# The second expert weights loaded as 96 rows per expert instead of 88

**Profile.** The page is one execution under the profiler, slowest core; times in us unless marked ns, Lnnn a source line. Parts: engine busy times, 40 slices in busy tenths (PEclk is TensorE's granted clock), DMA queues, the critical chain, the costliest instruction groups (busy, mean ns, idle before and its releaser), DMA issues.

```text
span 764.5 us, 15811 instructions
## 1 busy us (share of the span) xinstructions
PE 619.0 (81%) x4135; PEld 469.8 (61%) x4135; DVE 471.2 (62%) x1416; ACT 197.6 (26%) x417; POOL 350.7 (46%) x381
## 2 busy tenths in 40 slices
PE   2999988987976541099999999999999989988881
PEld 2455655654654330087788888788888878855541
DVE  2349488668466662079965666556666656626886
ACT  2246755653553220021111111111111111110000
POOL 0024223668688877334444444444454444422333
PEclk9999999999876765589999999999999999999996
DMA  8006920121222226868889889999999988743652
GB/s 292 0 1 175 286 78 26 46 92 51 78 92 100 78 100 206 257 194 255 248 251 283 259 273 280 273 271 288 279 284 276 268 228 218 197 163 123 213 196 75
DMA packets 94180, 140.47 MB, mean 184 GB/s; under 512 B 14656, under 2 KB 69677, under 8 KB 94144
## 3 DMA queue, kind: packets, MB, share of 16 engines
q1 hardware_dynamic: 56512, 90.83, 39.5%
q10 hardware_dynamic: 25344, 23.65, 10.9%
q0 software_dynamic: 12288, 25.56, 9.7%
HBM read 103.70 MB, written 44.65 MB: 194 GB/s over the span
## 4 chain that ended last, share of the span: by engine, by line
PE 45%; DVE 19%; DMA 14%; issue 9%; POOL 5%; ACTq 4%; ACT 3%; POOLq 0%; SPq 0%; DVEq 0%
DMA xg<-expert_inputs 12%; PE PS L786 10%; PE PS L797 7%; DVE acc L1509 4%; POOL expert_inputs L1559 4%; ACTq L1044 4%; PE PS L500 3%; PE PS L775 3%; PE PS L839 3%; PE PS L847 2%; PE PS L634 2%; PE PS L657 2%; PE PS L521 2%; PE PS L512 2%; PE PS L522 1%
## 5 line engine op out<-in xcount | busy, mean ns | idle before, releaser
L1583 POOL DMA_INDIRECT choice_rows<-yb,dest x160 | 160.5, 1003 | 202.9 <-DVE yb L1435 187.3
L786 PE MATMUL PS<-xgT,w1b 128*88 128x128 f32 x1280 | 169.5, 276 | 4.9 <-DVE xgT L1416 4.8
L797 PE MATMUL PS<-w2b,hx 88*128 88x256 f32 x640 | 164.3, 379 | 0.0
L786 PEld LDWEIGHTS PS<-xgT,w1b 128*88 128x88 f32 x1280 | 148.2, 158 | 10.4 <-DVE xgT L1416 8.2
L1040 ACT ACTIVATE hx<-PS 88x256 f32<-88x256 f32 x160 | 60.8, 380 | 285.7 <-PE PS L786 219.3
L1559 POOL DMA_INDIRECT expert_inputs<-h,slot_i x96 | 105.7, 1101 | 26.6 <-issue 25.2
L797 PEld LDWEIGHTS PS<-w2b,hx 88*128 88x128 f32 x640 | 108.7, 190 | 8.8
L1435 DVE COPY yb<-PS 128x256 f32<-128x256 f32 x160 | 67.8, 424 | 74.3 <-PE PS L797 69.3
L775 PE MATMUL PS<-cs,xg 128*128 128x128 f32 x320 | 63.7, 281 | 51.3 <-DMA xg<-expert_inputs 51.1
L1416 DVE COPY xgT<-PS 128x256 f32<-128x256 f32 x160 | 66.8, 417 | 54.5 <-PE PS L775 51.3
L775 PEld LDWEIGHTS PS<-cs,xg 128*128 128x128 f32 x320 | 43.4, 143 | 75.0 <-issue 31.8
(11 more groups left out here) (162 smaller groups left out, 750.7 us busy)
## 6 DMA issues: line engine op xcount, KB each, us to landing
w1b<-w_t SPq DMA_DIRECT2D x160, 176.0 KB, 4.3
w2b<-w_t SPq DMA_DIRECT2D x160, 176.0 KB
xg<-expert_inputs ACTq DMA_DIRECT2D x160, 131.5 KB, 5.2
yg<-choice_rows SPq DMA_DIRECT2D x16, 768.0 KB, 4.4
expert_inputs<-zero_rows SPq DMA_DIRECT2D x8, 1052.0 KB, 15.2
mod_row<-modulation_rows SPq DMA_DIRECT2D x8, 512.0 KB, 4.2
choice_rows<-yb,dest POOLq DMA_INDIRECT x160
out<-acc ACTq DMA_DIRECT2D x16, 128.0 KB, 2.8
```

Source lines behind the costliest of these rows:

```text
L786: last = mm(PS[0:IP, 4 + b, i * P:(i + 1) * P], w1b[:, slot, c, i * IP:(i + 1) * IP], xgT[:, b, c, :], start=(c == 0), stop=(c == EC - 1))
L797: last = mm(PS[:, 6 + b, 0:E], hx[:, slot % PARTS, i, :], w2b[:, slot, i, :], start=(i == 0), stop=(i == IC - 1))
L1583: g.indirect_dma_start(out=y_dram, out_offset=bass.IndirectOffsetOnAxis(ap=dest[:, tile % RING:tile % RING + 1], axis=0), in_=yb[:, tile % ...
```

**Starting point.**

| what | value |
|---|---|
| median of three runs | 763.82 us (760.92 to 764.04) |
| the profiled execution's own time | 766.26 us |
| its span in the trace | 764.5 us |
| TensorE matmuls busy, share of the span | 619.0 us, 81% |
| VectorE busy | 471.2 us, 62% |
| GpSimd busy | 350.7 us, 46% |
| ScalarE busy | 197.6 us, 26% |
| bytes moved by DMA | 140.47 MB |

**Reference program.**

```python
probs = jax.nn.softmax(x @ gate_w.T, axis=-1)
topk_w, topk_idx = jax.lax.top_k(probs, K)                       # K = 6 of 64 experts
...
h = jax.nn.silu(jnp.einsum('th,eih->tei', x, experts_w1))        # inner width 176
y = jnp.einsum('tei,ehi->teh', h, experts_w2)
routed_out = jnp.einsum('teh,te->th', y, combine)
...
return (routed_out + shared_out).reshape(orig_shape)
```

**Patch.** The host lays out each expert's second weights in 96 rows, the last eight being copies of row 87. The tile `w2b` has 96 partitions and one DMA per tile loads all 96 rows. The matmul reads the first 88 only. Nothing else differs.

```diff
 IP = INNER // IC
+IP_ROWS = 96
...
-        w2b = late("w2b", [IP, RING, IC, E])
+        w2b = late("w2b", [IP_ROWS, RING, IC, E])
...
-                    last = mm(PS[:, 6 + b, 0:E], hx[:, slot % PARTS, i, :], w2b[:, slot, i, :],
+                    last = mm(PS[:, 6 + b, 0:E], hx[:, slot % PARTS, i, :], w2b[0:IP, slot, i, :],
                               start=(i == 0), stop=(i == IC - 1))
...
+    row_of = np.minimum(np.arange(IP_ROWS), IP - 1)
...
-        "w2_t": lay(np.asarray(L0_ffn_experts_w2).reshape(NEXP, E, IC, IP).transpose(0, 3, 2, 1)).reshape(NEXP, IP, IC * E),
+        "w2_t": lay(np.asarray(L0_ffn_experts_w2).reshape(NEXP, E, IC, IP).transpose(0, 3, 2, 1).reshape(NEXP, IP, IC * E)[:, row_of]),
```

**Effect.** The edit saved 0.72% of the run time.

The changed kernel takes 757.42 us (median of 18 runs, 751.28 to 760.63), the kernel before 762.57 us beside it (18 runs, 757.86 to 766.43): a ratio of 0.9928, 95% interval 0.9903 to 0.9953, about 5 us less. The profiled execution took 757.51 us, with a span of 755.7 us.

The account below looks back on a forecast made before the run. In the routed stage TensorE and the DMA engines were taken to limit each other. Gathers landing sooner would save 9 to 18 us under a ceiling of about 20; 11 us was taken, giving 753 us, 738 to 768 8 times in 10.

Parts of the forecast that it names:

- The main cause: Routed stage, `w2b` loads: 88 rows on 11 engines, 8 each, become 96 on 16, 6 each; fullest engine 43 KB, afterwards about 39.
- A gather ... should land 0.5 to 1 us sooner, for some 18 rounds 9 to 18 us: Routed stage, gathers of `xg`: queued behind 9% less, each lands sooner, saving 9 to 18 us; 11 us was taken.
- less backlog: Routed stage, gathers of `xg`: besides queueing behind 9% less, they meet less waiting work; no separate size given.
- some 9.5 us of transfer: Loads of `w2b`: 16 KB x 160 = 2.6 MB more at 276 GB/s, if the engines were equally loaded.
- The rival: Routed stage: split already balanced over time (mean share 0.95), 2.6 MB only lengthen gathers, about 771 us; slower given 0.20.
- The ceiling: Routed stage: the gain cannot exceed TensorE's waits for `xg` there, 51.1 less the first 31.4, about 20 us.
- the missing landing time of `w2b`: Profile page before: landing times for `w1b` and `xg`, none for `w2b`; said to fit an uneven split without showing it.

**Why the prediction was right in direction and too large in size.**

The forecast was 753 us, 11 us less than the kernel before, in a range of 738 to 768; measured were 757.42 against 762.57, 5.15 us less.

**The main cause, that an uneven split of the load becomes even, is right.** Small packets that mark the end of a load went from 11 to 16 per load. The times follow the rows that the fullest DMA engine gets. With 90 rows (15 engines, 6 rows each) the kernel took 758.28 us beside 766.61 for the kernel before; with the 96-row layout but only 88 rows loaded (11 engines, 8 rows) it took 767.0; with 128 rows (16 engines, 8 rows) 763.42, in spite of 13.1 MB more than before; with 92 rows (4 engines, 23 rows) 886.37 in its one run. Loading the 88 rows as 80 and 8 gave 759.33 beside 763.17 without any added byte.

The time is gained in the routed stage (from the first turn of a tile to the last product with `w2b`), where TensorE waits less for gathered rows: 6.5 us after the change, 19.7 before. In five profiled executions that differ by 13.7 us in this stage, the stage less TensorE's waits for gathers is the same within 1.4 us. The first gather of a round causes most of these waits (18.9 of 19.6 us before, 5.8 of 6.4 after, without the stage's first round).

| second weights | rows on the fullest engine | first gather of a round, from its issue to TensorE's turn of it, us (mean of the last 18 of 20 rounds) | TensorE's waits for gathers but the very first, us | routed stage, us | stage less waits, us |
|---|---|---|---|---|---|
| 88 (before) | 8 | 4.88 | 19.7 | 351.3 | 331.6 |
| 96 laid out, 88 loaded | 8 | 4.59 | 14.3 | 344.8 | 330.5 |
| 128 | 8 | 4.42 | 13.1 | 345.0 | 331.9 |
| 90 | 6 | 4.16 | 8.0 | 338.6 | 330.6 |
| 96 (after) | 6 | 4.09 | 6.5 | 337.6 | 331.1 |

The waits of the three kernels between before and after, in the table's order (us in total, times, longest, which is the very first):

```profile
PE PS L776 <- DMA xg<-expert_inputs: 45.2, 18, 30.9
```

```profile
PE PS L776 <- DMA xg<-expert_inputs: 46.0, 20, 32.9
```

```profile
PE PS L776 <- DMA xg<-expert_inputs: 41.0, 19, 33.0
```

The trace doesn't tell DMA engines apart, so that a gather is late because it queues behind weights on the fullest engine fits all of this, but was not seen directly. Nor is it the whole account: with the load split into 80 and 8 rows the fullest engine also has 6, yet TensorE waits only 0.5 us for gathers, and 8.7 us for first weights instead.

**The term that was mis-sized: "A gather ... should land 0.5 to 1 us sooner, for some 18 rounds 9 to 18 us".** By the table the first gather of a round came 0.3 to 0.8 us sooner with 6 rows than with 8, and TensorE waited 5 to 13 us less. The 0.8 and the 13 rest on the one profiled execution of before, which lies near the top of its times (766.26 us of 757.86 to 766.43); against the kernel that loads 88 rows from the new layout, and takes as long as before, they are 0.5 and 7.8 us. The prediction had no row for its size: 9% of the 4.3 to 5.0 us that it had read for a gather is about 0.4 us, and the rest was put down to "less backlog". The page's landing times of the gathers, 5.2 us before and 5.6 after, don't speak against it: the trace shows a landing for only 60 of the 160 gathers before (those of the first, second and fifth of the eight slots) and 20 after (those of the third), so the two medians are of different gathers.

**A term that was missing: part is given back in the shared expert's stage.** From the last product of the routed stage to the end the profiled execution takes 90.1 us before and 93.3 after. Where the granted clock was 1.00 throughout, 24 products with `down_sb` in the chain take 5.46 us; after the change two of these groups fall into stretches of ten microseconds with a mean granted clock of 0.83, partly at 1.2 instead of 2.4 GHz, and take 7.06 and 7.13 us. These are rows of the chain after, then before (start us, us, what):

```profile
675.29 5.46 PE PS L848 x24
...
693.24 7.06 PE PS L848 x24
...
712.79 7.13 PE PS L848 x24
```

```profile
687.34 5.46 PE PS L847 x24
...
705.29 5.46 PE PS L847 x24
...
723.24 5.46 PE PS L847 x24
```

TensorE had been busy 49.93 of the 50 us from 600 to 650 after the change, and 44.54 before it. In the order of that busy time, from 36.79 us with 92 rows to 49.93, the eight profiled kernels show 0, 0, 0, 1, 1, 2, 2 and 2 slowed groups: two also with 90 rows (93.4 us to the end) and with the loads left out (93.5), one each with 128 rows and with two loads (91.7), none with 88 rows from the new layout (90.1). So 7.2 us gained in the routed stage (344.8 with 88 rows from the new layout, 337.6 after) less 3.2 given back leave 4, close to the 5.15 measured. In the profiled pair itself 13.7 us gained less 3.2 given back, and less 1.7 by which the stage starts later, leave the 8.8 us between the two spans.

That the fuller stage brings the clock down is argued from these executions; no run changed the clock alone, and the give-back may be smaller in other executions. The mean granted clock of whole executions, which holds the earlier stages too, is no lower after: 0.9235 in the mean of 18, against 0.9218 (19) and 0.9233 (12) for the kernel before beside the other experiments. It matters to the time, though: of the changed kernel's executions, the three at 0.930 to 0.931 took 751.28 to 752.56 us, and the eight at 0.918 to 0.920, the profiled one among them, 754.82 to 760.63.

**The cost of the added bytes, "some 9.5 us of transfer", didn't appear at that size.** 13.1 MB more with 128 rows didn't slow the kernel against before, and 12.45 MB more than with 90 rows cost 5.1 us. A price of a few microseconds for the added 2.6 MB isn't excluded: 96 rows (0.9928) are no slower than the split into 80 and 8 without added bytes (0.9941), but that one has its own new waits, and 90 rows have the lower ratio, 0.9874, within overlapping intervals. The rival, that a mean DMA share of 0.95 leaves no idle engines, fell with it: the share was 1.04 after the change, so it can pass 1 and isn't a utilization. Its "about 771 us" isn't its own sum either: the 763.8 us that the prediction started from and 9.5 make 773.

**The ceiling, "about 20 us", held, in part by luck:** with 152 of the 160 loads left out the kernel took 741.36 us beside 763.17, 21.8 less. But in the profiled executions the routed stage became 27.1 us shorter (351.3 to 324.2), more than the matmul side's 19.7 us of waits from which the ceiling was read, and 3.4 us were given back later.

**A reason that was worth nothing:** the missing landing time of `w2b`. It is missing after the change too, with 16 engines; with 90 and 128 rows it is there; and two other kernels here lack it for `xg`.

**What to carry to other kernels.**

Count the rows of a DMA as it will be shared: here 88, 90, 92, 96 and 128 rows went to 11, 15, 4, 16 and 16 engines, and the rows on the fullest engine told more than the bytes; a few dead rows, or two loads, can cost less than an uneven one. The small packets on two pages that differ only in one load give the change in its number of engines. When a stage is near TensorE's own pace, the gain is bounded by the waits that TensorE still has, and a later stage can give some of it back, as here 3.2 us at a lower granted clock: compare stage by stage, not only the ends. Before two landing times are compared, ask which transfers they are of: here 60 gathers before and 20 others after.

**What the runs showed of the hardware that was not expected.**

- Loads on only four engines slowed the issue of other loads on their queue: with 92 rows a `w1b` load took 1,904 ns to issue (median) where it took 333 with 96, and landed after 11.7 us where it took 4.8 (medians of the 60 and 40 loads whose landing the traces show).
- The DMA share of a stretch passes 1 (1.04 at 292 GB/s), and at one share, 0.95, the engines moved 276 GB/s with 88 rows and 325 with 128.
- The same 24 products cost 5.46 us at a granted clock of 1.00 and about 7.1 in stretches with a mean of 0.83, and the more TensorE had been busy from 600 to 650 us (44.54 before, 49.93 after), the more of the slow groups came behind it (none before, two after).
